# The convolution moved into layer 2, its weights issued earlier, layer 2 opened on fewer waits, and the W1 sums in another order

### What does this kernel compute?

```python
def _quantize(W):
    gamma = jnp.mean(jnp.abs(W))
    return jnp.clip(jnp.round(W / (gamma + EPS)), -1.0, 1.0)

# x + memory block
old_memory = short_mem[:, :t]
compression = conv(old_memory, conv_w, window_strides=(rate,), padding='VALID') + conv_b
new_short = concatenate([short_mem[:, t:], inputs], axis=1)
new_conv = concatenate([conv_mem[:, tc:], compression], axis=1)
x = x + concatenate([new_conv, new_short], axis=1)     # inputs = ctx, memory = layernorm(x)
# x + ffn block, on layernorm(x)
h = relu(einsum('bsd,fd->bsf', x, quantize(W1)) + b1)
x = x + einsum('bsf,df->bsd', h, quantize(W2)) + b2
```

### Which lines change?

The W1 sums are added in another order, with fewer dummy matmuls between them, and the first W1 chunk is quantised in pieces of 128, 128 and 256 columns. The loads of the convolution's weights wait for the total of W1 and for GpSimd's signs, not for the quantisations. Sides of W2 chunks 0 to 2 come on ScalarE after hidden chunks 11, 13 and 15. The transposes of the convolution's rows run after step 5 of layer 2, the convolution after step 8; ScalarE copies the transposed rows after the sides of chunk 6, and the memory root follows the sides of chunk 8. Layer 2 opens when 14 hidden chunks have left PSUM, where it was 16. VectorE sums the convolution's strips ahead of the last tile's statistics.

```diff
@@ -49,8 +49,12 @@
 SIGN_SIZE = 0.5
 WARM_ROWS = 6
 WARM_TURN = 3
-W1_SUM_ORDER = (0, 1, 2, 3, 4, 5, 6, 7, 8, 9)
-W1_SUM_WARM = (0, 0, 0, 8, 8, 6, 3, 3, 2, 0)
+W1_SUM_ORDER = (0, 1, 2, 3, 4, 5, 6, 8, 7, 9)
+W1_SUM_WARM = (0, 0, 0, 8, 6, 4, 0, 0, 2, 0)
+W1_FIRST_CUTS = ((0, 1), (1, 2), (2, CD))
+CONV_TURN_AT = 5
+CONV_AT = 8
+W2_SIDES_AFTER = (11, 13, 15)
 TILE_ORDER = (2, 3, 0, 1)
 WQ_LEAD = 5
 DMA = 16
@@ -178,7 +182,7 @@
         total_ready = sem("total_ready")
         thr_ready = [sem("w1_thr_ready"), sem("w2_thr_ready")]
         w2_sides_made = sem("w2_sides_made")
-        w1_half_quant = sem("w1_half_quant")
+        w1_first_quant = sem("w1_first_quant")
         w1_quant = sem("w1_quant")
         w2_quant = sem("w2_quant")
         b1_capped = sem("b1_capped")
@@ -248,7 +252,9 @@
                 load_x(1, j)
             for k in range(CD):
 
-                sp.wait_ge(w1_quant, (k + 1) * RATE)
+                if k == 0:
+                    sp.wait_ge(total_ready, 1)
+                sp.wait_ge(w1_signs_made, (k + 1) * RATE)
                 sp.dma_start(conv_wt[:, k * RATE:(k + 1) * RATE, :].rearrange("p r d -> p (r d)"), conv_w[k]).then_inc(
                     conv_w_loaded[k], DMA)
 
@@ -381,16 +387,16 @@
                     abs_sum_w2(c // 2)
                 if c == 7:
                     root(0, CONV, CONV + 1, 2 * T + 1)
-                if c == CF - 3:
+                if c in W2_SIDES_AFTER:
+                    side_w2(W2_SIDES_AFTER.index(c))
+            for c in range(len(W2_SIDES_AFTER), CF):
+                side_w2(c)
+                if c == 6:
 
                     act.wait_ge(conv_turned, 1)
                     nc.scalar.activation(conv_t[:, :, :].rearrange("p k w -> p (k w)"), ps[0][:, :],
                                          ACT.Copy).then_inc(conv_t_ready, 1)
-                if c >= CF - 2:
-                    side_w2(c - (CF - 2))
-            for c in range(2, CF):
-                side_w2(c)
-                if c == 7:
+                if c == 8:
                     root(0, T, 2 * T, 3 * T + 1)
                 if c == 12:
                     root(1, T, 2 * T, 4 * T + 1)
@@ -550,8 +556,8 @@
             after(link(nc.vector.tensor_scalar(b1_s[:, :], b1, B1_CAP, -B1_CAP, ALU.min, ALU.max)))
             nc.vector.tensor_scalar(b1_s[:, :], b1_s[:, :], SCALE, None, ALU.mult).then_inc(b1_capped, 1)
             dve.wait_ge(total_ready, 1)
-            quantise_w1(0, slice(0, DH)).then_inc(w1_half_quant, 1)
-            quantise_w1(0, slice(DH, D)).then_inc(w1_quant, 1)
+            for first, end in W1_FIRST_CUTS:
+                quantise_w1(0, slice(first * P, end * P)).then_inc(w1_first_quant, 1)
             for c in range(1, WQ_LEAD):
                 quantise_w1(c).then_inc(w1_quant, 1)
             memory_means(0)
@@ -586,17 +592,21 @@
                 elif c == 10:
                     threshold(1)
                     minus_threshold(1)
-            more_w2(2)
-            dve.wait_ge(conv_done, 1)
-            dve.wait_ge(conv_bias_loaded, DMA)
-            so_far = conv_bias[COMP_AT:P, :]
-            for r in reversed(range(RATE)):
-                if r < RATE - 1:
-                    dve.wait_ge(conv_summed, RATE - 1 - r)
-                nc.vector.tensor_tensor(conv_sum[COMP_AT:P, :], ps[1][r * STRIP:(r + 1) * STRIP, :], so_far,
-                                        ALU.add).then_inc(conv_summed, 1)
-                so_far = conv_sum[COMP_AT:P, :]
-
+                if c - 1 in W2_SIDES_AFTER:
+                    more_w2(1)
+
+            more_w2(1)
+
+            def sum_conv():
+                dve.wait_ge(conv_done, 1)
+                dve.wait_ge(conv_bias_loaded, DMA)
+                so_far = conv_bias[COMP_AT:P, :]
+                for r in reversed(range(RATE)):
+                    if r < RATE - 1:
+                        dve.wait_ge(conv_summed, RATE - 1 - r)
+                    nc.vector.tensor_tensor(conv_sum[COMP_AT:P, :], ps[1][r * STRIP:(r + 1) * STRIP, :], so_far,
+                                            ALU.add).then_inc(conv_summed, 1)
+                    so_far = conv_sum[COMP_AT:P, :]
 
             for j in range(HALVES):
                 dve.wait_ge(xs_loaded[HALVES + j], DMA)
@@ -613,18 +623,23 @@
                 add_memory(1, t).then_inc(x1_made, 1)
                 more_w2(1)
 
-            after(link(add_memory(1, T - 1)))
-            dve.wait_ge(conv_summed, RATE)
-            comp_rows = x1[COMP_AT:P, 1, T - 1, :]
-            nc.vector.scalar_tensor_tensor(comp_rows, conv_sum[COMP_AT:P, :], consts[COMP_AT:P, C_COMP:C_COMP + 1],
-                                           comp_rows, ALU.mult, ALU.add).then_inc(x1_made, 1)
-            for t in range(T):
+            added = link(add_memory(1, T - 1))
+            for t in range(T):
+                if t == T - 1:
+                    sum_conv()
+                    after(added)
+                    dve.wait_ge(conv_summed, RATE)
+                    comp_rows = x1[COMP_AT:P, 1, T - 1, :]
+                    nc.vector.scalar_tensor_tensor(comp_rows, conv_sum[COMP_AT:P, :],
+                                                   consts[COMP_AT:P, C_COMP:C_COMP + 1], comp_rows, ALU.mult,
+                                                   ALU.add).then_inc(x1_made, 1)
                 dve.wait_ge(x1_made, T + t + 1)
                 made = stats(1, T + t, x1[:, 1, t, :])
                 if t > 0:
                     variance(1, T + t - 1, last)
                 last = made
-                more_w2(1)
+                if t < T - 1:
+                    more_w2(1)
             variance(1, 2 * T - 1, last)
             memory_means(1)
             inverse_root(1, T, 2 * T, 5, SCALE)
@@ -707,15 +722,14 @@
                 if c == 0:
 
                     pe.wait_ge(xt_ready, (g + 1) * T)
-                    if g == 0:
-                        pe.wait_ge(w1_half_quant, 1)
                 elif g == 0:
 
-                    pe.wait_ge(w1_quant, c + 1)
+                    pe.wait_ge(w1_quant, c)
                 for k in range(CD):
-                    if n == 0 and k == CD // 2:
-
-                        pe.wait_ge(w1_quant, 1)
+                    if n == 0:
+                        for piece, (first, _) in enumerate(W1_FIRST_CUTS):
+                            if first == k:
+                                pe.wait_ge(w1_first_quant, piece + 1)
                     for part in (xt_hi, xt_lo):
                         last = nc.tensor.matmul(z_bank(g, c)[:, :], w1_q[:, c, k * P:(k + 1) * P], part[:, k, :],
                                                 start=(k == 0 and part is xt_hi), stop=(k == CD - 1 and part is xt_lo))
@@ -727,7 +741,7 @@
                 pe.wait_ge(h_ready, c + 1)
                 if c == 0:
 
-                    pe.wait_ge(h32_ready, CF)
+                    pe.wait_ge(h32_ready, CF - MM1_BANKS + MM2_BANKS)
                 for t in TILE_ORDER:
                     for part in (h_hi, h_lo):
                         last = nc.tensor.matmul(y0_banks[t][:, :], part[:, c, t * P:(t + 1) * P], w2_q[:, c, :],
@@ -767,27 +781,30 @@
                 layer1(0, c)
                 if c == 11:
                     w2_total()
-                if c == CF - 3:
-
-                    pe.wait_ge(conv_norm, 1)
-                    for k in range(CD):
-                        last = nc.tensor.transpose(ps[0][:, k * P:(k + 1) * P], conv_rows[:, k * P:(k + 1) * P],
-                                                   ident[:, :])
-                    last.then_inc(conv_turned, 1)
-
-
-            pe.wait_ge(conv_t_ready, 1)
-            for k in range(CD):
-
-                pe.wait_ge(conv_w_loaded[k], DMA)
-                for r in range(RATE):
-                    last = nc.tensor.matmul(ps[1][r * STRIP:(r + 1) * STRIP, :], conv_t[:, k, r * STRIP:(r + 1) * STRIP],
-                                            conv_wt[:, k * RATE + r, :], start=(k == 0), stop=(k == CD - 1),
-                                            tile_position=(0, r * STRIP))
-            last.then_inc(conv_done, 1)
+
+            def turn_conv():
+                pe.wait_ge(conv_norm, 1)
+                for k in range(CD):
+                    last = nc.tensor.transpose(ps[0][:, k * P:(k + 1) * P], conv_rows[:, k * P:(k + 1) * P], ident[:, :])
+                last.then_inc(conv_turned, 1)
+
+            def conv():
+                pe.wait_ge(conv_t_ready, 1)
+                for k in range(CD):
+
+                    pe.wait_ge(conv_w_loaded[k], DMA)
+                    for r in range(RATE):
+                        last = nc.tensor.matmul(ps[1][r * STRIP:(r + 1) * STRIP, :],
+                                                conv_t[:, k, r * STRIP:(r + 1) * STRIP], conv_wt[:, k * RATE + r, :],
+                                                start=(k == 0), stop=(k == CD - 1), tile_position=(0, r * STRIP))
+                last.then_inc(conv_done, 1)
 
             for c in range(CF):
```

(4 more changed lines are left out.)

### Where does the old version spend its time?

How to read it: one execution, slowest core, us unless ns; L and a number is a source line. 1 busy time by engine, 2 the same in 40 slices (tenths; PEclk the granted TensorE clock), 3 DMA queues, 4 the chain that set the end, 5 groups by cost and what they waited for, 6 DMA issues and landing times.

```text
span 152.4 us, 1951 instructions; the slowest of 8 cores (147.8 to 152.4 us)
## 1 busy us (share of the span) xinstructions
PE 134.3 (88%) x716; PEld 68.6 (45%) x716; DVE 105.0 (69%) x208; ACT 85.1 (56%) x142; POOL 43.6 (29%) x35
## 2 busy tenths in 40 slices
PE   1009899899999994999999999999999999999990
PEld 1006599344444531244444554444444444444690
DVE  0379896997799975798999739677888759310110
ACT  3004786389977999866914968776777700000000
POOL 3005999999980000000000000000000000897000
PEclk9999999999999999599999999999999999999999
DMA  4899999999999734000000000000000000005611
GB/s 105 248 311 303 341 322 352 331 318 318 329 347 333 262 110 176 0 0 0 4 0 0 0 0 0 6 0 0 0 0 0 0 4 0 0 1 220 261 43 30
DMA packets 5387, 19.35 MB, mean 127 GB/s; under 512 B 609, under 2 KB 865, under 8 KB 4482
## 3 DMA queue, kind: packets, MB, share of 16 engines
q1 hardware_dynamic: 5378, 19.22, 38.4%
HBM read 17.12 MB, written 2.10 MB: 126 GB/s over the span
## 4 chain that ended last, share of the span: by engine, by line
PE 66%; DVE 15%; DMA 9%; ACT 7%; issue 1%; SPq 0%
PE ph L720 21%; PE po L746 14%; PE ph L733 10%; PE po L733 10%; DMA w_raw<-conv_w 5%; DMA consts_xs<-memory_rows 4%; PE ps L691 3%; DVE w_q L495 3%; PE po L819 3%; DVE bn L420 3%; DVE h_parts L507 3%; ACT w_q L317 2%; ACT h_parts L356 2%; ACT h L360 2%; DVE x L454 2%; PE ps L819 2%
## 5 line engine op out<-in xcount | busy, mean ns | idle before, releaser
L720 PE MATMUL ph<-xt_hi,w_q 128*128 128x512 f16 x128 | 48.5, 379 | 0.7 <-DVE w_q L495 0.7
L720 PE MATMUL ph<-xt_lo,w_q 128*128 128x512 f16 x128 | 48.5, 379 | 0.0
L283 POOL TENSOR_SCALAR w_q<-w_raw 128x512 f16<-128x512 f32 x16 | 32.2, 2041 | 10.8 <-DMA w_raw<-w 10.8
L289 POOL TENSOR_TENSOR x<-x,b_all 128x512 f32<-128x512 f32 x8 | 9.8, 1268 | 84.8 <-DVE b_all L657 84.8
L507 DVE TENSOR_TENSOR h_parts<-h,h_parts 128x512 f16<-128x512 f32 x32 | 22.7, 716 | 10.5 <-ACT h L360 10.5
L356 ACT ACTIVATE h_parts<-ph,b_s 128x512 f16<-128x512 f32 x32 | 22.6, 705 | 11.7 <-PE ph L720 11.7
L360 ACT ACTIVATE h<-ph,b_s 128x512 f32<-128x512 f32 x32 | 22.6, 705 | 0.0
L746 PE MATMUL po<-w_q,h_parts 128*128 128x512 f16 x96 | 21.1, 379 | 0.0
L691 PE MATMUL ps<-ident 128*128 128x256 f16 x72 | 12.3, 326 | 9.2 <-DVE x L454 9.2
L720 PEld LDWEIGHTS ph<-xt_hi,w_q 128*128 128x128 f16 x128 | 12.6, 98 | 15.8 <-issue 1.1
L720 PEld LDWEIGHTS ph<-xt_lo,w_q 128*128 128x128 f16 x128 | 12.5, 98 | 14.6
(11 more groups left out here) (75 smaller groups left out, 128.2 us busy)
## 6 DMA issues: line engine op xcount, KB each, us to landing
w_raw<-w SPq DMA_DIRECT2D x8, 512.0 KB, 14.1
w_raw<-conv_w SPq DMA_DIRECT2D x4, 1024.0 KB, 11.7
w_raw<-w SPq DMA_DIRECT2D x3, 1024.0 KB, 19.4
x<-x_rows SPq DMA_DIRECT2D x4, 512.0 KB, 15.7
out_rows<-x SPq DMA_DIRECT2D x7, 256.0 KB, 2.1
consts_xs<-memory_rows SPq DMA_DIRECT2D x3, 512.0 KB, 19.8
w_raw<-w SPq DMA_DIRECT2D x4, 256.0 KB, 15.9
consts_xs<-memory_first_rows SPq DMA_DIRECT2D x1, 528.0 KB, 4.8
```

The source lines that it names most:

```text
L283: nc.gpsimd.tensor_scalar(w1_q[:, c, :], w1_raw[:, c, :], 0.0, SIGN_SIZE, ALU.is_ge, ALU.subtract).then_inc(w1_signs_made, 1)
L720: last = nc.tensor.matmul(z_bank(g, c)[:, :], w1_q[:, c, k * P:(k + 1) * P], part[:, k, :], start=(k == 0 and part is xt_hi), stop=(k == C ...
```

### What were the times without the change?

| | |
|---|---|
| time, median of three runs | 152.44 us |
| profiled execution, its own time | 154.21 us |
| its span on the slowest core, core 0 | 152.4 us |
| spans of the other cores | 147.8 to 151.9 us |
| TensorE busy / VectorE / ScalarE | 134.3 / 105.0 / 85.1 us |
| TensorE idle for the first W1 chunk, ending 27.31 us | 0.7 us |
| TensorE idle for the convolution's weights, core 0 / core 3 | 2.2 / 1.6 us |
| granted clock of core 0 from 62.0 to 65.4 us / core 3 | 0.55 / 1.00 |
| 24 of the 32 convolution matmuls (128x512 f32), back to back | 2.78 us |
| hidden chunk 11 finished on ScalarE | 51.7 us |
| two sides of W2 on ScalarE, one chunk | 1.22 us |
| layer 2 of group 0, core 0 | 61.87 to 92.95 us |

### What did the forecast say?

The prediction took program order on ScalarE and VectorE to bound the kernel: new waits outweigh three gains, so layer 2 ends at 96.7 us against 92.95. 152.4 + 3.7 = 156.1 us; predicted 156.0 us, range 152.6 to 158.5.

### Did it help?

Slower: a run takes 5.4% more time than it did.

| | before | after |
|---|---|---|
| time, median of four executions | 152.56 us | 160.95 us |
| profiled execution, its own time | 154.21 us | 161.32 us |
| profiled execution, span on its slowest core | 152.4 us | 159.5 us |
| layer 1 of group 0 starts, that core | 27.31 us | 27.70 us |
| layer 2 of group 0 starts | 61.87 us | 57.68 us (step 1: 61.22) |

The change makes the kernel slower by 5.4%: the ratio of after to before is 1.0541, with a 95% interval of 1.0499 to 1.0583. In some executions of these kernels the cores of a die show a lower clock and take longer; ratios and intervals are of the other executions.

A forecast was written before the change was run, and what follows sets the result against it.

The forecast's parts named there:

- the stall before step 7: In layer 2, W2 chunk 7 is ready at 75.5 us while TensorE wants it at 71.1: 4.4 us idle.
- the three gains: Layer 1 starts 1.1 us earlier; the convolution weights' wait, 2.15 us, and layer 2's slow start, 1.7 us, go.
- the other side: Sides start without threshold wait, transposes do not delay the root, only gains count: about 149.5 us; faster by over 0.5%: 0.13.
- the opening of layer 2: ScalarE idles for W2's threshold; layer 2 opens at 56.1 us, its second chunk waits until 59.7.
- the clock: TensorE's idle in layer 2 could bring half clock again, 1.7 us more.
- The sum: Whole kernel: 152.4 + 3.7 = 156.1 us.
- what follows is unchanged: After the idle, nine steps of 1.73, convolution 3.9 and group 1 transposes 1.74 end layer 2 at 96.7 us; the rest unchanged.
- the start of layer 1: Ten fewer dummy matmuls and a smaller first piece start layer 1 about 1.1 us earlier.
- the base and the gains: Whole kernel: base of 152.4 us; gains of 1.1 us at layer 1, 2.15 and 1.7 us around layer 2's opening.

The follow-up runs named there:

- the early weights alone: Kernel before, with only the loads of the convolution's weights waiting for the W1 total and GpSimd's signs, not the quantisations: 151.48 us, ratio 0.9910.

### Why was the prediction right in direction and too small?

**The main cause.** ScalarE executes in program order, and the change put a wait for TensorE in the middle of its W2 work: the copy of the transposed convolution rows, which needs step 5 of layer 2 done (a step is layer 2's work on one W2 chunk, counted from 0), stood in front of the sides of chunks 7 and 8 and of the memory root (the square root for the norm of the memory rows), behind which VectorE's later W2 chunks stand. ScalarE waited 3.45 us, VectorE 5.8 us for the root, and TensorE 4.1 us for W2 chunk 7; the clock then halved for 2.5 us of extra time. With only that copy moved behind the root the kernel took 154.66 us instead of 160.95, at full clock. With two more moves on ScalarE (the second root behind the last sides, the first sides behind hidden chunks 13 and 14) it took 152.38 us, 0.9954 of before (0.9918 to 0.9989). So the order of ScalarE's queue makes the slowdown. That the convolution's new place costs nothing is not shown: with the early weights alone, which that kernel also has, the ratio was 0.9910 (0.9885 to 0.9934), and the 0.7 us between the two belong to the rest of the change, the 2.4 us of holes at the opening of layer 2 among it.

**Right: the stall before step 7.** It was forecast at 4.4 us, because the root would come only behind the transposes, the copy and sides 7 and 8. It measured 4.1 us, with the root at 73.5 us (forecast 72.9) and the chunk at 76.3 (forecast 75.5). The forecast's own terms do not quite give its figures: from the second step at 59.7 us, five steps of 1.73 and 0.45 for the transposes give 68.8 and not 69.4, and from there the copy and two pairs of sides (3.05 us) put the root at 71.9 and not 72.9. Chunk 7 is then ready at 74.7 and wanted at 70.5, an idle of 4.1 us; the two slips nearly cancelled in the idle but put step 7 0.8 us too late. Nor do the three gains, 1.1, 2.15 and 1.7 us, give the 149.5 us named for the other side; they give 147.5.

**Right: the opening of layer 2.** Forecast was that ScalarE idles for the W2 threshold, that layer 2 opens 29.9 us after the start of layer 1 and its second step 33.5 us after it (56.1 and 59.7 less 26.2). Measured: 57.68 - 27.70 = 29.98 us, and 61.22 - 27.70 = 33.52.

**Mis-sized: the clock.** The sum left half clock out, and named it as a possible 1.7 us on top. It came on all eight cores and cost 2.5 us on the slowest, 1.9 to 3.0 on the others (steps 7 and 8 took 5.3 to 6.5 us, where two steps take 3.46). The trace of before already showed the clock down behind an idle of 2.15 us on one core; an idle twice as long should have been priced at half clock in the likeliest case. The Trainium skill, "TensorE: Matmul & The Clock Gate", section "Wait — 56ns, not 53.3ns?", gives 426.7 ns between starts of 512-column matmuls on the cold array against 215.7 when warm. The trace agrees: steps of eight such matmuls took 1.73 us at full clock and the second four of step 7, at half clock on the slowest core after, took 1.71 us, 4 x 0.43 us.

**Failed: "what follows is unchanged" behind the stall.** The forecast let nine steps, the convolution and the transposes of group 1 run on without a hole. But the late convolution sum now closes the norm of group 1, ScalarE waited 11.75 us for it, and did three pairs of sides and four moves behind it before the first copy of group 1's transposes; TensorE idled 1.1 us, and the transposes behind it took 0.4 us more than without an idle. With the second root moved behind the last sides the idle was gone from the trace of every core, though the time could not resolve it (a ratio of 1.0492, 1.0400 to 1.0583, against 1.0541).

**Mis-sized: the start of layer 1.** The forecast was 1.1 us earlier, carried through to the end. On the slow cores the gap from the last size to the last sum fell from 1.02 to 0.31 us, and that from the last sum to layer 1 from 0.95 to 0.82: 0.84 us in place. It did not show where it counts: over the eight cores layer 1 started 26.88 us into the span before and 26.47 after (means), and at 27.70 on the core that was slowest after, since the starts differ by 2 us between cores with the arrival of their loads. With the W1 sums changed alone the kernel took 151.98 us, a ratio of 0.9970 (0.9934 to 1.0006).

**Failed: the base and the gains, both taken from one core of one execution.** The forecast added 3.7 us to 152.4 us and gave the sum as the time. But 152.4 us is the span of core 0 in an execution that itself took 154.21 us, 1.8 us more than its span; the median was 152.44. On that core the forecast counted 3.85 us of gain, 2.15 for the wait for the convolution's weights and 1.7 for the half clock behind it. No other core of that trace had the half clock, and none waited more than 1.6 us. The early weights alone removed all but 0.3 us of the wait on every core and gave 151.48 us, a ratio of 0.9910 (0.9885 to 0.9934): a real gain, but of 1.4 us. The whole change bought this and spent it again, with more, on waits.

**The sum, span against span.** The forecast's 156.1 us is a span. On the slowest core after, layer 1 started at 27.70 us where the forecast had 26.2: 1.5 more. The half clock added 2.5 and the end of layer 2 another 1.5; step 7 came 0.7 sooner after the start of layer 1 than forecast, the convolution took 0.3 less than the 3.9 forecast, and the last store ended 2.0 us behind the last VectorE operation, where it was 3.2 on core 0 before: 1.2 less. That gives 159.4 us against a span of 159.5. This execution took 161.32 us, again 1.8 more than its span, and the median of four was 160.95. The terms add up on one core's trace; only the stall with its half clock is also shown by a change of its own, 154.66 us in place of 160.95.

### What carries over to other kernels?

An operation moved to where "its engine has time" takes its wait with it: look at what stands behind it in the queue of every engine that it needs, not only at the engine that computes. Put a wait for a slow partner behind the work on which that partner's next step depends, or a circle of short waits becomes one long one. Compare a span with a span and a time with a time, and do not count a gain from one core's trace before the other cores and executions show it. And price a hole in TensorE's work with the half clock behind it, not by its length alone.

### What did the runs show of the hardware?

The granted clock fell behind TensorE's idle of 4.1 us on every core in each of the three kernels that had it, and on no core of the two variants of the change that did not (steps 7 and 8, 72 to 84 us); an idle of 2.15 us brought it down on one core of the kernel before (0.55 from 62.0 to 65.4 us), one of 1.6 us did not on two others, nor one of 1.9 us on any core of the kernel with all three moves on ScalarE.

Fewer dummy matmuls may have a price that was not expected. In the profile of the W1 sums alone, one core of eight started layer 1 at 1.2 GHz, though it had idled only 0.63 and 0.54 us, between tiny matmuls of one column (start us, us, engine, line, operation):

```profile
24.53 0.61 PE L679 MATMUL po<-wsum,thr_units 128*128 128x1 f32 x4 [0.63 <-DVE h_parts L482]
...
26.14 0.59 PE L720 MATMUL ph<-xt_hi,w_q 128*128 128x512 f16 x1 [0.54 <-DVE w_q L496]
26.52 0.63 PE L720 MATMUL ph<-xt_lo,w_q 128*128 128x512 f16 x1
```

A matmul shows 0.63 us there, against 0.38 at full clock; the first eight took 3.2 us instead of 1.73, and that core was the slowest of the profile, at 151.1 us. The same stood on one core each of two other kernels with the shorter sequence (26 to 30 us, granted clock 0.57 and 0.60), again the slowest of their profiles, and on none of the 16 core traces of the two kernels with the old one. The clocks of all executions point the same way: in the three kernels that have the shorter sequence and no idle of 4.1 us, 12 of 208 core executions had a mean clock below 0.995, and none of 56 with the early weights alone. They do not tell where in the kernel the clock fell, and the W1 sums alone still had the wait for the convolution's weights, so it is not shown as caused; it stays open whether it eats part of the 0.84 us.
